# Short GpSimd memsets in the projection stage, logarithm operations moved to the attention stage, and GpSimd's third parts behind VectorE's next rotated sum

**Profiler page.** One profiled execution on the slowest core, in us unless ns is written; L12 is line 12 of the kernel. 1 busy time (PEld: TensorE's weight loads), 2 busy tenths in 40 slices (PEclk: granted clock), 3 DMA queues, 4 the chain that ended last, 5 costly groups with the idle time before them and its releaser, 6 DMA issues. The chain is left out here.

```text
span 989.0 us, 22461 instructions
## 1 busy us (share of the span) xinstructions
PE 903.5 (91%) x8728; PEld 432.5 (44%) x8728; DVE 805.0 (81%) x1740; ACT 587.0 (59%) x681; POOL 190.6 (19%) x289
## 2 busy tenths in 40 slices
PE   1748999999789999999999999999999997999998
PEld 1424555555323333333333332323332325888887
DVE  7964777777689999999999999999999914655554
ACT  2414444445226777878888888788888895322221
POOL 8546444445510000000000000000000003200000
PEclk9977999999759999999999999999999995999999
DMA  5370778778675142424232424242424000000000
GB/s 167 126 200 16 238 221 254 244 253 280 155 206 163 43 77 47 76 49 75 50 77 48 80 45 80 44 77 49 80 44 82 2 3 1 1 13 1 11 11 11
DMA packets 60281, 91.37 MB, mean 92 GB/s; under 512 B 8864, under 2 KB 45216, under 8 KB 59800
## 3 DMA queue, kind: packets, MB, share of 16 engines
q1 hardware_dynamic: 60184, 90.04, 35.7%
HBM read 50.46 MB, written 37.98 MB: 89 GB/s over the span
## 5 line engine op out<-in xcount | busy, mean ns | idle before, releaser
L1387 ACT ACTIVATE x_probs<-S 128x1024 f32<-128x1024 f32 (+1 forms) x416 | 423.4, 1024 | 130.1 <-PE S L1296 118.2
L1427 DVE TENSOR_REDUCE x_pmax<-ring 128x1 f32<-128x512 f32 x768 | 475.6, 680 | 10.7 <-PE ring L1236 6.5
L1267 PE MATMUL U<-x_probs,x_v 128*9 128x256 f32 (+1 forms) x3328 | 258.9, 383 | 8.5 <-ACT x_u L1378 8.1
L1296 PE MATMUL S<-x_q,x_k 54*128 54x256 bf16 (+1 forms) x1664 | 251.3, 278 | 0.0
L1236 PE MATMUL ring<-x_k,x_q 51*128 51x512 bf16 x768 | 228.7, 395 | 11.8 <-DVE x_pmax L1427 9.3
L1296 PEld LDWEIGHTS S<-x_q,x_k 54*128 54x128 bf16 (+1 forms) x1664 | 86.7, 95 | 160.8 <-issue 84.8
L1236 PEld LDWEIGHTS ring<-x_k,x_q 51*128 51x128 bf16 x768 | 71.8, 95 | 84.5 <-DVE x_pmax L1427 74.2
L948 ACT ACTIVATE s_probs<-S 128x1024 f32<-128x1024 f32 x64 | 51.7, 811 | 84.5 <-PE S L878 83.3
L1401 POOL TENSOR_TENSOR x_mparts<-x_nmax,x_zero 128x8 bf16<-128x8 f32 x32 | 6.4, 200 | 485.4 <-DVE x_nmax L1437 485.4
L1267 PEld LDWEIGHTS U<-x_probs,x_v 128*9 128x9 f32 (+1 forms) x3328 | 50.2, 88 | 112.2 <-issue 67.2
L1658 ACT ACTIVATE e_silu<-S 128x512 f32<-128x512 f32 x64 | 38.3, 598 | 100.6 <-PE S L1593 100.5
(11 more groups left out here) (185 smaller groups left out, 952.9 us busy)
## 6 DMA issues: line engine op xcount, KB each, us to landing
scr_ks<-c_k SPq DMA_DIRECT2D x48, 400.2 KB, 7.6
x_k<-scr_ks SPq DMA_DIRECT2D x64, 300.2 KB
scr_v<-c_v SPq DMA_DIRECT2D x8, 936.0 KB, 9.0
x_v<-scr_v SPq DMA_DIRECT2D x32, 234.0 KB, 4.8
c_ctx<-in_ctxT SPq DMA_DIRECT2D x8, 800.5 KB, 6.3
e_wd<-scr_ks_self SPq DMA_DIRECT2D x8, 384.0 KB, 4.8
scr_qs<-xn SPq DMA_DIRECT2D x48, 64.0 KB, 3.5
x_q<-scr_qs SPq DMA_DIRECT2D x64, 48.0 KB
```

The source lines that it names most:

```text
L1267: mm = pe.matmul(U[32 * t:32 * t + VW, 0:T], vv[g][0:m, kt, t, :], probs[0:m, (g * KT + kt) % 4, par, j * T:(j + 1) * T], start=(kt == 0), ...
L1296: return pe.matmul(S[0:m, u % 2, par, j * T:(j + 1) * T], kb[g][rows, j, kt * P:kt * P + m], qb[g][rows, j, :], start=True, stop=True)
L1387: act.activation(probs[0:m, u % 4, :, :], S[0:m, u % 2, :, :], ACT.Exp)\
L1427: dve.tensor_reduce(pmax[i][:, par, TT * j + qt, c:c + 1], ring[r][:], AX.X, ALU.max).then_inc(drained, 1)
```

**Timings so far.**

| what | us |
|---|---|
| median of 3 runs (lowest, highest) | 990.77 (989.16, 991.03) |
| the profiled execution, its own time | 990.75 |
| its span | 989.0 |
| busy in the span: TensorE matmul, VectorE, ScalarE, GpSimd | 903.5, 805.0, 587.0, 190.6 |
| VectorE busy in 10 to 20, 20 to 30, 30 to 40, 40 to 50 us | 9.37, 9.54, 9.93, 9.89 |
| VectorE's last operation of the projection ends | 54.64 |
| first score product of the attention stage starts (TensorE L823) | 57.38 |
| first score product for the exponentials starts (TensorE L874) | 77.26 |
| TensorE busy share from 80 us to the end, by window | 0.82 to 0.98 |

**Task.**

```python
x = x + self_attn(layernorm(x))      # rotary positions, causal, 16 heads of 8
x = x + cross_attn(layernorm(x), ctx, weights)   # scores + log(weights + 1e-20)
x = x + moe_ffn(layernorm(x))        # 8 experts, top 2
# x: 8 batches x 256 tokens x 128;  ctx: 8 x 1601 x 128;  weights: 8 x 1601

def proj(w, b):                      # q, k, v of self-attention
    return (x_normed @ w.T + b).reshape(B, T, 16, 8).transpose(0, 2, 1, 3)
q, k = rope(proj(WQ_w, WQ_b)), rope(proj(WK_w, WK_b))
scores = where(causal, q @ k.T / sqrt(8), -inf)
attn = softmax(scores) @ v
```

**Modification.** GpSimd sets only the columns of ones in `v_all` and in the context values; memsets of bfloat16 tiles whose rows have even length are written as float32 pairs. The three GpSimd operations and two ScalarE copies on the logarithm move to the first three batches of the attention stage, and its store to batch 4. Copies of the masks and of the identity move from VectorE to ScalarE. GpSimd's third part of q (k) in a chunk waits until VectorE has made the next chunk's rotated sum of q (k). The stores of the late first parts and the loads of the query weights are issued in the projection stage; in the attention stage the transfers of the maxima rows are issued ahead of the next batch's loads.

```diff
--- before.py
+++ after.py
@@ -64,6 +64,7 @@
 HALF = P // 2
 
 LOG_SHIFT = 20
+ONE_PAIR = float(np.array([0x3F803F80], np.uint32).view(np.float32)[0])
 
 CK = 512
 NC = N // CK
@@ -199,13 +200,19 @@
         act.activation(self.lw[:], self.lw[:], ACT.Ln, bias=self.lbias[:], scale=float(2 ** LOG_SHIFT))\
            .then_inc(self.log_steps, 1)
 
+    def pool_ones(self, pool):
+
+        for i in range(2):
+            columns = self.vb[i][:].rearrange("p g t (h v) -> p g (t h) v", h=4)
+            pool.memset(columns[:, :, 0:4 * (KT - 1), DK:DK + 1], 1.0).then_inc(self.ones_set, 1)
+            pool.memset(self.vb[i][:, :, KT - 1, :], 1.0).then_inc(self.ones_set, 1)
+
     def pool_log(self, pool):
-
-        for i in range(2):
-            pool.memset(self.vb[i][:], 1.0).then_inc(self.ones_set, 1)
         pool.wait_ge(self.log_steps, 1)
         pool.tensor_scalar(self.lw[:], self.lw[:], -LOG_SHIFT * float(np.log(2.0)), None, ALU.add)\
             .then_inc(self.log_steps, 1)
+
+    def pool_log_rest(self, pool):
         pool.wait_ge(self.log_steps, 3)
         pool.tensor_tensor(self.lrest[:], self.lw[:], self.lp[0][:], ALU.subtract).then_inc(self.log_steps, 1)
 
@@ -233,17 +240,21 @@
         self.fills = 2 * len(kb)
 
     def fill(self, pool, slots, queries):
+
         for i in slots:
-            pool.memset(self.kb[i][:], 1.0).then_inc(self.filled, 1)
-            pool.memset(self.qb[i][:], queries).then_inc(self.filled, 1)
-
-
-def store_parts(sp, operands, early, late, stored, ready=((None, 0),) * 3):
+            for tile, value in ((self.kb[i], 1.0), (self.qb[i], queries)):
+                flat = tile[:]
+                if tile.shape[-1] % 2 == 0:
+                    flat, value = flat.bitcast(F32), ONE_PAIR if value else 0.0
+                pool.memset(flat, value).then_inc(self.filled, 1)
+
+
+def store_parts(sp, operands, early, late, stored, ready):
 
 
 
     o = slice(early, N) if late else slice(0, early)
-    for which, (sem, value) in enumerate(ready):
+    for which, sem, value in ready:
         if sem is not None:
             sp.wait_ge(sem, value)
         for dst, part, parts in operands:
@@ -458,7 +469,7 @@
 
 
 def self_projection_stage(nc, io, scr, banks, x, xn, xnT, v_all, bo, U, stacks, operands, mask,
-                          ident, identb, context):
+                          ident, identb, context, queries):
     with ExitStack() as ctx:
         def sb(name, shape, dt=F32):
             return ctx.enter_context(nc.sbuf_tensor("p_" + name, shape, dt))
@@ -497,10 +508,13 @@
                 sp.dma_start(bo[:], io["sbo"]).then_inc(w_in, 16)
                 sp.dma_start(mask32[:], io["masks"]).then_inc(masks_in, 16)
                 context.load_first(sp, io)
-                store_parts(sp, operands, N // 2, 0, stacks.stored, [(n, NC) for n in (first, second, third)])
+                queries.load(sp, io)
+                store_parts(sp, operands, N // 2, 0, stacks.stored,
+                            [(which, sem, NC) for which, sem in enumerate((first, second, third))])
                 sp.wait_ge(stacks.filled, stacks.fills)
                 sp.wait_ge(stacks.stored[0], 16 * 2 * NPROD)
                 load_self_operands(sp, scr, stacks, 0, 0)
+                store_parts(sp, operands, N // 2, 1, stacks.stored, [(0, first, 2 * NC)])
 
             @block.tensor
             def _(pe):
@@ -533,32 +547,36 @@
                 for c in range(NC):
                     if c + 1 < NC:
                         norm_scalar_out(act, nm, banks[5:7], xnT, c + 1)
+                    if c == 0:
+                        act.wait_ge(masks_in, 16)
+                        for i in range(2):
+                            act.copy(mask[:, i, :, :],
+                                     mask32[:, i, :].unsqueeze(1).broadcast_to([P, 4, P]))
+                        act.wait_ge(cst_in, 16)
+                        act.copy(identb[:], ident[:])
                     o = slice(c * CK, (c + 1) * CK)
                     for i in range(2):
                         act.wait_ge(whole, 2 * c + i + 1)
                         act.copy(part[i][0][:, o], turned[i][0][:]).then_inc(first, 1)
-                    if c == 0:
-                        context.scalar_log_part(act, 0)
                     for i in range(2):
                         act.wait_ge(rest_s, 2 * c + i + 1)
                         act.copy(part[i][1][:, o], rest[i][:]).then_inc(second, 1)
-                    if c == 1:
-                        context.scalar_log_part(act, 1)
 
             @block.gpsimd
             def _(pool):
                 pool.memset(context.lbias[:], 1e-20 * 2 ** LOG_SHIFT).then_inc(context.ones_set, 1)
-                pool.memset(v_all[:], 1.0).then_inc(ones_set, 1)
+                pool.memset(v_all[:].rearrange("p t h v -> p (t h) v")[:, :, DK:DK + 1], 1.0)\
+                    .then_inc(ones_set, 1)
                 stacks.fill(pool, range(2), 0.0)
-                context.pool_log(pool)
+                context.pool_ones(pool)
                 for c in range(NC):
                     for i in range(2):
                         pool.wait_ge(second, 2 * c + i + 1)
+                        if c + 1 < NC:
+                            pool.wait_ge(whole, 2 * (c + 1) + i + 1)
                         pool.tensor_tensor(part[i][2][:, c * CK:(c + 1) * CK], rest[i][:],
                                            part[i][1][:, c * CK:(c + 1) * CK], ALU.subtract)\
                             .then_inc(third, 1)
-                    if c == 1:
-                        context.pool_log_third(pool)
 
             @block.vector
             def _(dve):
@@ -571,11 +589,6 @@
                     norm_stats(dve, nm, x, b)
                 norm_aggregate(dve, nm, range(NT))
                 norm_vector(dve, nm, x, xn, 1)
-                dve.wait_ge(masks_in, 16)
-                for i in range(2):
-                    dve.tensor_copy(mask[:, i, :, :], mask32[:, i, :].unsqueeze(1).broadcast_to([P, 4, P]))
-                dve.wait_ge(cst_in, 16)
-                dve.tensor_copy(identb[:], ident[:])
                 dve.wait_ge(w_in, 16 * NW)
                 dve.wait_ge(ones_set, 1)
                 for c in range(NC):
@@ -769,12 +782,11 @@
                                      mrows[MC * par:MC * (par + 1), :]).then_inc(m_in[s], 16)
 
                 load_values(0, 0)
-                store_parts(sp, operands, N // 2, 1, stacks.stored)
+                store_parts(sp, operands, N // 2, 1, stacks.stored, [(2, None, 0), (1, None, 0)])
+                maxima_rows(SA, 0)
                 load_self_operands(sp, scr, stacks, 1, 1)
                 load_values(1, 1)
                 sp.dma_start(wo[:], io["swo"]).then_inc(wo_in, 16)
-                queries.load(sp, io)
-                maxima_rows(SA, 0)
                 sp.wait_ge(stacks.stored[1], 16 * 2 * NPROD)
 
                 def batch(b, s, half, first, last):
@@ -795,7 +807,7 @@
                         context.store(sp, scr, b - 1, 1 - s, drained, base(b, False))
                     if b >= 3:
                         queries.store(sp, scr, q_stored, b - 3)
-                    if isinstance(b, int) and b == 1:
+                    if b == 4:
                         context.store_log(sp, scr)
                     if last:
                         load_cross_keys(sp, scr, next_stacks, 0, 1)
@@ -954,6 +966,8 @@
                             context.scalar_first(act, s, half, base(b, first) + (0 if first else 5), drained)
                         if u == 4:
                             context.scalar_second(act, s, b)
+                        if u == 6 and b in (1, 2):
+                            context.scalar_log_part(act, b - 1)
 
                 over_pairs(batch)
                 evacuate(G - 1, B * G - 1, True)
@@ -1002,6 +1016,12 @@
                     context.pool_third(pool, s, b)
                     if not first:
                         queries.pool_bias(pool, x, b - 1)
+                    if b == 0:
+                        context.pool_log(pool)
+                    if b == 1:
+                        context.pool_log_rest(pool)
+                    if b == 2:
+                        context.pool_log_third(pool)
 
                 over_pairs(batch)
                 queries.pool_split(pool, drained, AFTER, q_stored, B - 2)
@@ -1813,7 +1833,7 @@
             self_operands = [(scr["qs_self"], [lent[0], lent[1], lent[4]], Q_PART),
                              (scr["ks_self"], [lent[2], lent[3], lent[5]], K_PART)]
             self_projection_stage(nc, io, scr, banks, x, xn, xnT, v_all, bo, U[:], self_stacks,
-                                  self_operands, mask, ident, identb, context)
+                                  self_operands, mask, ident, identb, context, queries)
             self_attention_stage(nc, io, scr, ring, S4[:], U, x, v_all, bo, self_stacks, self_operands,
```

**Outcome.** The edit saved 1.2% of the run time.

The changed kernel takes 978.23 us (median of 4 runs, 976.83 to 978.93) against 990.59 us for the kernel before (median of 4); the ratio is 0.9876, 95% interval 0.9859 to 0.9893, so 1.24% or some 12.3 us are gained.

What follows compares the result with a forecast made beforehand. VectorE was taken to bound the projection stage, its SBUF-to-SBUF operations held while GpSimd works. Terms: 10.5 (projection) + 4.5 (maxima rows) - 1 (logarithm) = 14 us gained, so 976.8 us, range 971 to 983.

Steps and rivals of the forecast that it cites:

- The projection terms: Projection stage: 13 us gained from earlier first rotation and less stretching of rotated sums, about 10.5 reaching the attention stage's start.
- 3 us for the 16 normalisations: Projection stage, VectorE: the 16 normalisations, 12.65 us before, take an estimated 3 us once GpSimd's memsets and logarithm are away.
- a first rotation 9 us earlier: Projection stage, VectorE: first rotation comes about 9 us earlier, the weights' transfers holding the first product to about 14 us.
- 4 us more from the sums: Projection stage, VectorE: the rotated sums lose some 4 us more of stretching beside GpSimd's work.
- 10.5 were to reach the attention stage: Attention stage's start: about 10.5 of 13 us arrive, as held thirds, their stores, the reload and six late stores end projection.
- first product of the projection held to about 14 us by the weights' transfers: Projection stage's start: the weights, last of some 20 transfers, hold the first product to about 14 us.
- delay the stores of the early tokens: Projection stage, adverse case: held thirds delay early stores by a chunk, 8 us; with other losses near 995 us; slower 0.03.
- 4.5 us from the maxima rows: Attention stage's head: maxima transfers issued directly save 5.65 us at most; 4.5 counted, as batch 1's loads now come behind.
- 1 us had been charged: Attention stage: the logarithm's 11 us on GpSimd fall into batches paced by TensorE; a cost of 1 us is charged.

**Why the prediction was right, with one term that was not.**

**The main cause.** In the projection stage VectorE's normalisations, rotated sums and rests, which work from SBUF to SBUF, stood still while GpSimd worked, and VectorE paces that stage; the change takes GpSimd's work out of the way. (Its statistics of the tokens were not held: 8 took 1.65 us beside the memsets of the kernel before, and 1.64 us in the changed kernel, where the memsets were nearly over.) With the long memsets and the logarithm put back, and all else of the change kept, the kernel took 990.68 us (0.06% from the kernel before, interval -0.04 to 0.17%): with GpSimd's work back in the stage, the other edits together move the time by nothing that can be measured. Their effects cancel there: they cost 1.4 us in the projection stage and win 1.5 us at the head of the attention stage. Put back alone, the memsets cost 0.45% (983.27 us) and the logarithm 0.61% (984.29 us); together they cost 1.30%. Each of these shares is uncertain by 0.2 to 0.3%, so the 1.30 cannot be told from the sum of the two. What the copies moved off VectorE bring once GpSimd's work is gone was not tried; VectorE then waits 1.12 us for TensorE ahead of its first rotation, and the copies took 0.88 us in the kernel before, so the trace gives no reason to expect anything from them.

**How it was visible before.** VectorE was nearly always busy there, but its durations were uneven: the rotated sum of one shape took 0.69 us when GpSimd was idle and 2.77 us beside the logarithm, ending just after it. The rotations, which read one operand from PSUM, took 0.73 to 0.75 us beside GpSimd or without it. The Trainium skill, page "SBUF — State Buffer", section "Who interferes with whom", says that VectorE and GpSimd share one pair of ports, held for a whole instruction: against VectorE's operations with one SBUF input in their two-port mode, such as tensor_scalar, by any GpSimd instruction, and against those with two SBUF inputs by a GpSimd instruction that reads SBUF. The traces agree on what they show: memsets alone, which read nothing, stretched the normalisations from 4.19 to 8.88 us, and the logarithm's subtraction a two-input sum from 0.69 to 2.78 us. Whether a memset leaves a two-input operation alone, no run here shows.

**The projection terms held.** Foretold were 3 us for the 16 normalisations (12.65 us before), a first rotation 9 us earlier, 4 us more from the sums, so 13 us, of which 10.5 were to reach the attention stage. Measured: 4.19 us, 8.24 us, 4.13 us (12.37 less 8.24), 12.37 us, and 11.15 us. That the 4 us fit so well is in part luck: the sums lost all of their 6.1 us of stretching, and the held third parts put 1.95 us of it back on three rests of q, which the prediction did not have. It also had the first product of the projection held to about 14 us by the weights' transfers; the product did start at 14.14 us, but behind the transposes of two groups of four token tiles, with TensorE busy from 12.29 us on, and not in a wait for the weights. Of the 1.2 us that did not reach the attention stage, the trace suggests the six late stores now issued in the projection: their last issue ends at 45.54 us, after GpSimd's last third at 44.66, and the next stage starts 0.65 us later. This was not tried.

**The held thirds did no harm and no good.** In the changed kernel GpSimd holds back a chunk's third part until VectorE has made the next chunk's rotated sum. The prediction feared that this would delay the stores of the early tokens. The stores of the early thirds were issued from 34.77 us on; the third parts were ready at 34.59 us, and the queue, issuing since 27.42 us, was busy with the stores before them until 34.73. With the hold taken away the kernel took 978.1 us, against 978.23 with it: the hold only changes which operation of VectorE is stretched, a sum by 0.91 us or a rest by 0.65.

**The term that was mis-sized: 4.5 us from the maxima rows.** The prediction had the score products for the exponentials start upon the two transfers of the maxima rows, and so gain 4.5 of the 5.65 us by which these are issued earlier. They were issued 5.65 us earlier, counted from the stage's start, but the first score product for the exponentials came only 1.2 us earlier. The step that failed is that these products start upon the rows: that was so before, but a second wait stood just behind it. TensorE's program waits for the output weights Wo before the first batch, and Wo, once ahead of the rows in the queue, now came after them and four more transfers; TensorE sat idle for 5.89 us until it landed. With only the issue of Wo moved ahead of the rows, the product started at 59.94 instead of 64.91 us, which is 14.30 us after the stage's start (19.88 in the kernel before, 18.68 with the whole change), and the kernel took 973.73 us, 3.7 us (by the ratios) to 4.5 us (by the medians) less than the whole change. So, once the second wait was out of the way, that product came 5.58 us earlier within the stage than in the kernel before, more than the 4.5 counted.

**The logarithm cost nothing in the attention stage,** where 1 us had been charged. From the first to the last exponential it took 173.7 us with the logarithm's operations inside (66.4 to 240.1 us) and 173.8 us with them back in the projection stage (72.05 to 245.82 us). Each is one execution; the four kernels with the operations inside lie between 173.0 and 174.1 us. The kernel before took 175.1 us there (78.7 to 253.8), which would add some 1.4 us to the gain; with the memsets and the logarithm back and the new order of transfers kept it was 173.8 us. So this bit, if it is more than scatter, belongs to the other edits; which of them gives it is open.

In the profiled executions the lead is thus 11.15 us at the attention stage's start, 12.35 at the first product for the exponentials, 13.7 at the last exponential and 12.7 at the end; the 1.0 us lost at the end is not explained, and four executions of the changed kernel differ by 2.1 us. The forecast gain was 14 us: it had 0.65 us too little for the projection, 3.3 us too much for the rows, and a charge of 1 us that did not come; the forecast of 976.8 us was 1.4 us below the median of 978.23. The mechanism of the projection stage was right; that the sum came so close is partly luck, since the errors are of opposite sign.

**What to carry to other kernels.**

When an engine is busy without a gap, look at the spread of its durations for one shape: an operation that takes 0.69 us in one place and 2.77 in another is probably waiting inside, and the other engine's row that ends just before it is the first suspect, which putting that work back can test; work that nobody needs soon can then go elsewhere, as the logarithm's operations here went to a stage where they cost nothing. Shortening the memsets paid here (0.45% hung on them), although what they cost showed only inside VectorE's operations and not as a wait for GpSimd. When a transfer is moved ahead in a queue, look at every wait of the engine that it is to release, since whatever was overtaken may be the next thing it waits for.

**What the runs showed of the hardware.**

- GpSimd's memsets go by elements, not by bytes: 4096 bfloat16 per partition took 3.52 us, the same bytes as 2048 float32 1.81 us; 2048 bfloat16 took 1.81 us as well.
- A GpSimd operation on 8 partitions holds VectorE like one on 128: the 8x1601 subtraction took 3.22 us and stretched a 128x512 sum by 2.09 us. It is not shorter than one on 128 either: a 128x1601 subtraction of float32 took 3.22 us in the attention stage of the kernel before.
- TensorE came out of its wait for Wo at the lower of its two clock levels: the granted clock was 0.50 (1.2 of 2.4 GHz) from 64.9 to 71.0 us, after 5.9 us of idling, and 1.00 from 59.9 to 63.3 us with Wo issued early, when it had been busy without a gap for 4.5 us at 0.62. The first 512-column score product took 0.61 us in the one case and 0.38 in the other.
